# Decoder layer on one core: the barrier at the end of cross-attention without GpSimd's drain

## The chip, the cores and the metric

One core of a Trainium2 chip runs the whole layer as one program. The metric is the program's device time in microseconds (us); lower is better. TensorE does matrix products, VectorE, ScalarE and GpSimd do elementwise work, SyncE and ScalarE start plain DMA transfers, and GpSimd starts the indirect ones (scatters, and sums into rows of a tensor in memory). In the profile the engines are PE (PEld for its weight loads), DVE, ACT, POOL and SP. A q behind a name (POOLq) is the engine's sequencer, the part that reads the instruction stream, waits and branches; it can be further on in the stream than the engine itself.

## The reference, cut to what matters

```python
x = x + mamba2(layernorm(x), ...)                       # x is 32 x 100 x 256, float32
x = x + cross_attention(layernorm(x), ctx, ctx, mask)   # 16 heads of 16, ctx is 32 x 361 x 256
xf = layernorm(x).reshape(-1, 256)                      # 3200 tokens
topk_scores, topk_idx = top_k(xf @ Wg, 2)               # 2 of 8 experts
combine[n, topk_idx] = softmax(topk_scores)
eo = einsum('enh,ehc->enc', silu(einsum('nc,ech->enh', xf, W1)), W2)   # hidden 512
x = x + einsum('ne,enc->nc', combine, eo)
```

## The kernel before

The program has three blocks, one after the other: `mamba_block` (all 32 sequences), `cross_block` (attention, one sequence after the other) and `expert_block` (57 blocks of 128 rows, sorted by expert). In each block every engine has a stream of its own, ordered by hand and held together by semaphores. A block ends in a barrier over all five engines. It is made by `nc.Block()`, and its instructions carry the line of the `with` that opens the block's function: L73, L775 and L1824.

Routing runs along with attention. The class `Routing` works in groups of four sequences: layernorm into `rows` (`normalize`, L1720), transposes (`turn`, L1627), gate product (`gate`, L1636), the two best experts (`top`), a rank for each row among its expert's rows (`rank`, L1649 to L1653) and the target position `pos` (`positions`, L1772). Then GpSimd scatters the rows into the tensor `slots` (`slot_scratch` in memory) with one indirect DMA for 100 rows of 258 floats (`scatter`, L1690), two for each sequence. Groups 0 to 6 are finished in `cross_block`; group 6's eight scatters are the last that GpSimd does there. Group 7 has three sequences and group 8 one: their last steps stand at the head of `expert_block`, in this order:

- DVE: `top(7)`, `ranks_copy(7)`, `positions(7)`, the same for group 8, then the table of blocks (L2062 to L2087), which says for each block of 128 rows its expert and its first row.
- POOL: `scatter(7)` (six transfers) and `scatter(8)` (two), each behind `pos`.
- SP: loads of the weights `w_f` of experts 0 and 1 (L1889, 2048 KB each); those of experts 2 to 7 wait for the fifth block's rows.
- ACT: waits until every scatter has landed (L1984) and for the table, then loads the rows `x` of blocks 0 to 4 (L1990).
- PE: transposes `x` (L1925), first product (L1936), transposes (L1946), second product (L1956).

After that each block's result `y` is added into `out` by an indirect DMA with a sum (L2040). The sequences' attention results stand in `out` before: SP stores each (L946, L955), and at the end of `cross_block` waits for all of these stores and for the last of the split weights (L957), ahead of its own barrier DRAIN. The x load of block b waits for the sum of block b - 10 (`RING` is 10, `AHEAD` 5).

Of the kernel before, what the change touches and what calls it, by code (L numbers as in the profile page):

```python
# [765 lines left out]
def cross_block(nc, x_res, x_out, constants, routing, split, key_turn, query_turn):  # L766
# [8 lines left out]
    with ExitStack() as ctx:  # L775
# [109 lines left out]

            return type(m) is not int or 0 <= 2 * m + p + k < SEQS

        block = ctx.enter_context(nc.Block())

        @block.sync  # L890
        def _(sp):
# [1229 lines left out]
def build_decoder(nc, t, acc):  # L2121
    slots = nc.dram_tensor("slot_scratch", (SLOTS, ROW), F32).ap()
    split = nc.dram_tensor("split_scratch", (EXPERTS, 4, P, WPIECE), F32).ap()
    key_turn = nc.dram_tensor("key_turn", (2, 2, D, CP), F32).ap()
    query_turn = nc.dram_tensor("query_turn", (2, 2, D, L), F32).ap()
    with ExitStack() as outer:
        routing = Routing(nc, outer, slots, acc, t)
        with ExitStack() as ctx:
            x_res = ctx.enter_context(nc.sbuf_tensor("x_res", [L, SEQS, D], F32))
            cross_constants = CrossConstants(nc, ctx, t)  # L2130
            mamba_block(nc, x_res, t, cross_constants, routing)
            cross_block(nc, x_res, acc[0:TOKENS, :].rearrange("(s l) d -> s l d", l=L), cross_constants, routing, split,
                        key_turn, query_turn)
        expert_block(nc, routing, slots, acc, split)
# [74 lines left out]
```

How the kernel before makes its waits and increments, by code:

```python
def wait_before(eng, cell, waits):  # L48
    for s, v in waits:
        eng.wait_ge(s, v)
    eng.memset(cell, 0.0)
# [175 lines left out]
        @block.sync  # L229
# [10 lines left out]
                (dt_bias[:], t["dt_bias"].partition_broadcast(L)),  # L240
                (upto[:], t["upto"]), (after[:], t["after"]),
            ]
            for dst, src in loads:
                sp.dma_start(dst, src).then_inc(w_loaded, 16)
            sp.dma_start(d_skip[0:HEADDIM, :], t["d_even"].partition_broadcast(HEADDIM)).then_inc(w_loaded, 16)
            sp.dma_start(d_skip[HEADDIM:P, :], t["d_odd"].partition_broadcast(HEADDIM)).then_inc(w_loaded, 16)
            sp.dma_start(ones[:], t["ones"]).then_inc(w_loaded, 16)
            for g in range(1, GROUPS):
                sp.wait_ge(x_loaded, 16 * g)
                sp.dma_start(x_res[:, g * GROUP:(g + 1) * GROUP, :],
                             x_view[:, g * GROUP:(g + 1) * GROUP, :]).then_inc(x_loaded, 16)
            later.load(sp)
# [2 lines left out]
        @block.tensor  # L256
        def _(pe):
            pe.wait_ge(first_loaded, 16 * FIRST)
            def head_half(g, k):
                pe.wait_ge(v_norm, g + 1)
                if g >= 2 and k == 0:
                    pe.wait_ge(v_cb, (g - 2) * GROUP + GROUP)
                elif g or k:
                    pe.wait_ge(act_u, KD * g + k)
                for b in range(GROUP):
                    last = pe.transpose(norm_t[:, b * L:(b + 1) * L], normed[:, b, k * P:(k + 1) * P], ident[0:L, 0:L])
                last.then_inc(pe_norm_t, 1)
```

## Time and profile before

| | us |
|---|---|
| median of three runs | 1264.16 |
| lowest and highest | 1263.1, 1266.99 |
| the profiled execution's own time | 1267.57 |
| its span (first to last instruction) | 1265.8 |
| mean granted TensorE clock | 0.958 of full speed |

Starts in the profile are counted from the span's first instruction. Attention ends and the expert block begins a little after 1000 us. "Idle before" names how long an engine did nothing ahead of an instruction, and what ended that. Waits that a sequencer does appear under POOLq, SPq and so on.

### The profile page before, as it was taken

The numbers are of one execution on the slowest core, as the hardware profiler recorded it, in microseconds if no ns is written. First come the engines' busy times: TensorE is split into PE (matmuls) and PEld (weight loads), VectorE is DVE, ScalarE is ACT, GpSimd is POOL, SyncE is SP. The second block draws the span as 40 slices with busy tenths as digits, with TensorE's granted clock in tenths as the row PEclk, the third lists the DMA queues.
The fourth block names the chain that finished last, engine by engine and source line by source line (L and its number), as shares of the span: only waits on it lengthen the run. The fifth ranks groups of instructions, "written<-read, shape, count | busy, mean of one in ns | idle before, by whom it ended". The sixth has DMA issues, their size and how long they took to land. (4 is left out here: it accounts for less than half of the span.)

```text
span 1265.8 us, 28065 instructions
## 1 busy us (share of the span) xinstructions
PE 1157.5 (91%) x9931; PEld 944.0 (75%) x9931; DVE 832.3 (66%) x2718; ACT 598.5 (47%) x1234; POOL 407.6 (32%) x352
## 2 busy tenths in 40 slices
PE   4899999999967999999999999999999628999995
PEld 2566667766655888888888888888888426899994
DVE  5788888888645677777677686776777432444442
ACT  2665667656522445545445455455545212444441
POOL 1134344343441022113224233133231521444443
PEclk9899999999976999999999999999999958999998
DMA  4899980000027877886867977877966369444442
GB/s 133 188 198 197 204 174 1 1 1 1 1 69 165 203 168 196 213 195 188 230 154 199 241 183 209 197 185 205 231 173 159 96 236 386 79 81 76 77 74 32
DMA packets 171453, 189.92 MB, mean 150 GB/s; under 512 B 56553, under 2 KB 158902, under 8 KB 171318
## 3 DMA queue, kind: packets, MB, share of 16 engines
q1 hardware_dynamic: 150806, 166.50, 53.1%
q0 software_dynamic: 12304, 14.10, 6.9%
q10 hardware_dynamic: 8208, 7.53, 2.2%
q8 instruction: 83, 1.36, 0.5%
q14 instruction: 52, 0.43, 0.1%
HBM read 123.66 MB, written 91.09 MB: 170 GB/s over the span
## 5 line engine op out<-in xcount | busy, mean ns | idle before, releaser
L1374 DVE CUSTOM_DVE_ANT_0 scored<-psum_c,bias_row 100x362 f32<-100x362 f32 x512 | 263.4, 534 | 89.6 <-PE psum_c L1031 80.0
L1220 ACT ACTIVATE probs<-psum_c 121x800 f32<-121x800 f32 (+1 forms) x192 | 160.9, 838 | 75.2 <-PE psum_c L1056 75.2
L1031 PE MATMUL psum_c<-keys,queries 96*100 96x362 f32 x512 | 177.1, 375 | 8.8 <-DMA queries<-query_turn 7.3
L1052 PE MATMUL psum_c<-queries,keys 96*121 96x256 f32 (+1 forms) x768 | 160.6, 290 | 0.0
L296 PE MATMUL psum_m<-u_t,w_in 128*128 128x400 f32 x320 | 129.0, 538 | 8.6 <-DVE acc L543 8.6
L2040 POOL DMA_INDIRECT out<-y,x x57 | 88.2, 1547 | 144.1 <-DMA out<-y,x 113.0
L1056 PE MATMUL psum_c<-shift,shift_w 116*121 116x400 f32 (+1 forms) x384 | 133.4, 348 | 0.8 <-DVE shift L1383 0.8
L1052 PEld LDWEIGHTS psum_c<-queries,keys 96*121 96x121 f32 (+1 forms) x768 | 129.9, 184 | 1.7
L1031 PEld LDWEIGHTS psum_c<-keys,queries 96*100 96x100 f32 x512 | 83.0, 167 | 47.2 <-DVE row_max L1374 27.2
L1293 POOL TENSOR_TENSOR ctx_lo<-ctx_raw,ctx_hi 128x724 fp32r<-128x724 f32 x32 | 55.9, 1748 | 170.6 <-ACT ctx_hi L1184 170.6
L543 DVE SCALAR_TENSOR_TENSOR acc<-psum_m,conv_w,acc 128x396 f32<-128x396 f32 x144 | 88.6, 625 | 25.8 <-ACT acc L408 22.1
L2101 DVE TENSOR_TENSOR h_lo<-psum_f,h_hi 128x512 fp32r<-128x512 f32 x57 | 39.4, 692 | 92.1 <-ACT h_hi L2011 92.1
L1298 POOL TENSOR_TENSOR rstd_c<-var_eps_c,neg_half_c 100x1 f32<-100x1 f32 x32 | 17.8, 557 | 247.4 <-DVE var_eps_c L1340 247.4
L296 PEld LDWEIGHTS psum_m<-u_t,w_in 128*128 128x128 f32 x320 | 59.6, 202 | 47.2 <-DVE acc L543 12.3
L1956 PE MATMUL psum_f<-w_f,h_hi 128*128 x456 | 94.3, 292 | 0.1
L1073 PE MATMUL psum_c<-probs,val 121*32 121x100 f32 (+1 forms) x3072 | 92.6, 253 | 0.1
L1936 PE MATMUL psum_f<-w_f,x_hi 128*128 x228 | 89.0, 432 | 1.9 <-issue 1.4
L1073 PEld LDWEIGHTS psum_c<-probs,val 121*32 121x32 f32 (+1 forms) x3072 | 64.4, 110 | 30.5 <-issue 30.1
L472 POOL TENSOR_TENSOR mix<-rows,cb 100x800 f32<-100x800 f32 x32 | 60.2, 1881 | 74.0 <-ACT rows L441 44.8
L1196 ACT CAST k_hi<-psum_c 128x362 fp32r<-128x362 f32 x64 | 29.5, 462 | 108.7 <-PE psum_c L966 106.9
L1690 POOL DMA_INDIRECT slot_scratch<-rows,pos x64 | 65.4, 1022 | 31.4 <-issue 17.2
L1956 PEld LDWEIGHTS psum_f<-w_f,h_hi 128*128 128x128 f32 x456 | 74.6, 191 | 0.3 <-issue 0.3
(222 smaller groups left out, 2636.0 us busy)
## 6 DMA issues: line engine op xcount, KB each, us to landing
keys<-key_turn SPq DMA_DIRECT2D x96, 362.0 KB, 5.6
slot_scratch<-in_empty SPq DMA_DIRECT2D x3, 8643.0 KB, 94.1
w_f<-split_scratch SPq DMA_DIRECT2D x8, 2048.0 KB, 18.0
key_turn<-k_hi SPq DMA_DIRECT2D x32, 362.0 KB, 4.9
key_turn<-k_lo SPq DMA_DIRECT2D x32, 362.0 KB, 6.3
ctx_raw<-in_ctx_t SPq DMA_DIRECT2D x32, 361.0 KB, 6.4
queries<-query_turn SPq DMA_DIRECT2D x192, 50.0 KB, 6.2
ws_raw<-in_w SPq DMA_DIRECT2D x16, 512.0 KB, 6.8
```

The source lines that it names most:

```text
L296: last = pe.matmul(proj(g, k), w_in[:, d, cols:cols + P], u_t[g % 2][:, d, :], start=d == 0, stop=d == KD - 1)
L543: dve.scalar_tensor_tensor(a[:, :, back:], src[:, :, 0:L - back], conv_w[:, c, TAPS - 1 - back:TAPS - back], a[:, :, back:], ALU.mult, ALU ...
L1031: pe.matmul(psum[0:L, KV + (h + 1) % 2, 0:CP], queries[p][:, r, j * L:(j + 1) * L], keys[p][:, r, :], start=True, stop=True).then_inc(pe_m ...
L1052: pe.matmul(out[:, QW * j:QW * (j + 1)], keys[p][:, 2 * g + j, cols], queries[p][:, 2 * g + j, :], start=j == 0, stop=False)
L1056: last = pe.matmul(score_pairs(out), shift_w[:, g, cols], shift[p][:].rearrange("k (j l) -> k j l", j=2), start=False, stop=True)
L1073: last = pe.matmul(psum[VW * j:VW * (j + 1), O, g * L:(g + 1) * L], val[p][0:rows, c, HG * g + j, :], probs[g // 2][0:rows, c, at_col:at_c ...
L1220: act.activation(probs[pr][0:rows, c, :].rearrange("p (a b) -> p a b", b=2 * L), score_pairs(psum[0:rows, first:first + 2, :].rearrange("p ...
L1374: dve.tensor_tensor_reduce(out=scored[h % 2][:], in0=psum[0:L, KV + (h + 1) % 2, 0:CP], in1=bias_row[:], scale=1.0, scalar=-3e38, op0=ALU. ...
L1690: pool.indirect_dma_start(self.slots, bass.IndirectOffsetOnAxis(ap=self.pos[i][:, at:at + 1], axis=0), self.rows[i][:, at // 2, at % 2, :] ...
L1936: last = pe.matmul(psum[:, HID + b % 2, :], a[b % 2][:, d, :], w[:, e, d, :], start=d == 0 and a is x_hi and w is w1_hi, stop=d == KD - 1 ...
L1956: last = pe.matmul(psum[:, Y + b % 2, 0:D], a[b % 2][:, c, :], w[:, e, c, :], start=c == 0 and a is h_hi and w is w2_hi, stop=c == KH - 1 ...
L2040: pool.indirect_dma_start(acc, bass.IndirectOffsetOnAxis(ap=x[b % RING][:, D:D + 1].bitcast(I32), axis=0), y[b % YRING][:], None, compute_ ...
```

## The change

The block of attention is opened with a flag. The instructions of all engines that do work stay as they are and stand in the same order; only the barrier of L775 is built differently. GpSimd's DRAIN is gone: its stream goes from the last scatter to the EVENT_SEMAPHORE that waits for gather. The other four engines keep a DRAIN, and what it did with semaphores (wait until release is 0, raise gather) is done by an EVENT_SEMAPHORE of its own right behind it. The barriers of L73 and L1824 are as before.

```diff
@@ cross_block
-        block = ctx.enter_context(nc.Block())
+        block = ctx.enter_context(nc.Block(no_gpsimd_drain=True))
```

## Rows read from the trace of the kernel before

**Rows 1.** The page, part 1 and slices 2:

```profile
PE 1157.5 (91%) x9931; PEld 944.0 (75%) x9931; DVE 832.3 (66%) x2718; ACT 598.5 (47%) x1234; POOL 407.6 (32%) x352
PE   4899999999967999999999999999999628999995
```

**Rows 2.** Windows: stretch, us, busy time of engines, granted clock, DMA share, GB/s:

```profile
1004.50:1014.40 9.90, 0.00 (x0) 0.00 (x0) 0.31 (x2) 0.00 (x0) 4.08 (x4) 0.61 0.17 50
...
1014.40:1017.70 3.30, 2.09 (x14) 1.72 (x14) 2.17 (x24) 0.61 (x3) 0.00 (x0) 0.50 0.61 180
1017.70:1028.20 10.50, 0.75 (x5) 0.58 (x5) 6.57 (x34) 1.69 (x3) 8.27 (x8) 0.50 1.02 385
...
1034.30:1044.30 10.00, 6.64 (x18) 4.78 (x19) 1.28 (x3) 1.72 (x4) 0.00 (x0) 0.51 0.69 229
1044.30:1070.00 25.70, 19.96 (x129) 16.97 (x128) 8.51 (x16) 8.12 (x17) 5.27 (x4) 0.96 1.04 397
1070.00:1250.00 180.00, 178.09 (x1216) 161.29 (x1215) 80.69 (x151) 72.63 (x150) 78.55 (x52) 0.98 0.48 83
```

**Rows 3.** The barrier's instructions, L775: durations in ns, first and last start:

```profile
L775 POOLq EVENT_SEMAPHORE  x2: 17/17/17, 1014.2 to 1014.3; - x2
L775 ACTq DRAIN  x1: 493/493/493, 1002.7 to 1002.7; - x1
L775 PEldq DRAIN  x1: 1210/1210/1210, 1003.3 to 1003.3; - x1
L775 POOLq DRAIN  x1: 10630/10630/10630, 1003.5 to 1003.5; - x1
L775 DVEq DRAIN  x1: 375/375/375, 1004.5 to 1004.5; - x1
L775 SPq COMPARE_BRANCH  x1: 38/38/38, 1005.2 to 1005.2; - x1
L775 SPq DRAIN  x1: 7/7/7, 1005.3 to 1005.3; - x1
```

**Rows 4.** Timeline of POOL, 1003 to 1030: start, us, what:

```profile
1004.37 1.26 POOL L1690 DMA_INDIRECT slot_scratch<-rows,pos  x1 [0.23 <-issue]
1005.93 0.98 POOL L1690 DMA_INDIRECT slot_scratch<-rows,pos  x1 [0.31 <-issue]
1007.22 0.99 POOL L1690 DMA_INDIRECT slot_scratch<-rows,pos  x1 [0.30 <-issue]
1008.51 0.99 POOL L1690 DMA_INDIRECT slot_scratch<-rows,pos  x1 [0.30 <-issue]
1017.76 0.99 POOL L1690 DMA_INDIRECT slot_scratch<-rows,pos  x1 [8.26 <-DVE pos L1772]
1019.05 0.99 POOL L1690 DMA_INDIRECT slot_scratch<-rows,pos  x1 [0.30 <-issue]
...
1027.18 0.99 POOL L1690 DMA_INDIRECT slot_scratch<-rows,pos  x1 [0.30 <-issue]
```

**Rows 5.** Timelines of SP, DVE, ACT and PE, and L1984's row:

```profile
1014.39 0.93 SPq L1889 DMA_DIRECT2D w_f<-split_scratch  x2
1014.47 0.06 DVE L53 MEMSET idle_r<- 100x1 f32 x1 [9.66 <-PEq L775]
1025.40 0.20 DVE L2087 SCALAR_TENSOR_TENSOR table<-first,steps_r 1x57 int32<-1x57 f32 x1
L1984 ACTq EVENT_SEMAPHORE  x1: 38/38/38, 1031.2 to 1031.2; - x1
1032.18 4.59 ACTq L1990 DMA_DIRECT2D x<-slot_scratch  x5
1034.35 0.66 PE L1925 MATMUL psum_f<-ident_r,x 128*128 128x128 f32 x2 [14.51 <-DMA x<-slot_scratch]
1038.99 0.79 PE L1936 MATMUL psum_f<-w_f,x_hi 128*128 x1 [0.53 <-ACT x_hi L1999]
```

**Rows 6.** L1690, the scatters, in the whole program and at 1017 to 1030:

```profile
L1690 POOL DMA_INDIRECT slot_scratch<-rows,pos x64: 984/988/1388, 599.3 to 1027.2; - x64
  issue: 17.2, 62
DMA to landing us min/median/max: 2.7/6.2/8.5
L1690 POOL DMA_INDIRECT slot_scratch<-rows,pos x8: 988/988/1278, 1017.8 to 1027.2; - x8
```

**Rows 7.** The barriers of L73 and L1824:

```profile
L73 POOLq EVENT_SEMAPHORE  x2: 17/17/17, 360.7 to 360.7; - x2
L73 POOLq DRAIN  x1: 656/656/656, 359.5 to 359.5; - x1
L1824 POOLq DRAIN  x1: 6810/6810/6810, 1258.7 to 1258.7; - x1
```

**Rows 8.** Waits, 1036 to the end: engine, line, waited for, total, times, longest:

```profile
ACT x_hi L1999 <- DMA out<-y,x: 18.9, 4, 6.9
```

## The prediction

> **What bounds the kernel now.** The page first [rows 1]: PE is busy for 91% of the span, and in the 40 slices its digit is 9 nearly everywhere. There are only a few dips, and the one at the 33rd slice (6, then 2, then 8) is where attention ends and the experts begin. So what counts is not an engine's total but how long PE is kept from work in that dip. The windows show it cut in pieces [rows 2]: from 1004.5 to 1014.4 us PE, PEld and ACT do nothing at all and DVE 0.31 us; only POOL works, 4.08 us. Then come small routing steps, and PE's real work begins at 1034.35 [rows 5]. After 1070 PE is busy for 178.09 of 180 us: there the time cannot shrink, it can only start earlier.
>
> What holds everybody from 1004.5 to 1014.4 is the barrier [rows 3]. ACT's DRAIN ends at about 1003.2, PE's at 1003.3 + 1.2 = 1004.5, DVE's at 1004.9, SP's at 1005.35. POOL's begins at 1003.5 and takes 10.63 us, to 1014.1; gather is read at 1014.2 and release given at 1014.3. DVE's row says what its 9.66 us of idleness waited for: L775 [rows 5]. The leader is thus the last by 14.1 - 5.35 = 8.8 us. Its engine issued the last scatter of group 6 from 1008.51 to 1009.50 [rows 4], so 5.6 us of those 10.63 come before that scatter has been issued, and 4.6 us after it.
>
> **What the change removes.** It takes POOL's DRAIN away, 10.63 us, and nothing that does work. The two pieces of it have different covers. POOL's sequencer stood at the DRAIN at 1003.5, while four scatters, begun at 1004.37 to 1008.51, were still to be issued by its engine [rows 4]: I read from this that a sequencer instruction there does not wait for the engine's queue unless it is a DRAIN. Without it gather reaches 4 when SP arrives, 1005.35, and from the DRAIN's end to release took 0.2 us in the profile, so release is at about 1005.5. It moves by 8.8 us.
>
> **What it adds.** The other four engines' DRAIN is split in a DRAIN and an EVENT_SEMAPHORE. A barrier semaphore instruction takes 17 ns [rows 3]; only SP's is on the path: under 0.1 us. I leave it in rounding.
>
> **What of the 8.8 us arrives.** After release the chain in the profile is: DVE's top, rank and positions of group 7, the first scatter at 1017.76, eight scatters, their landing, x loads, PE. From release to the first scatter are 17.76 - 14.3 = 3.4 us; moved, `pos` is there at about 1009.0. But the engine of POOL still issues group 6's last scatter until 1009.50, and between two scatters lie 0.30 us [rows 4], so the next can begin at 1009.80. The new wait is POOL's own queue, 0.8 us later than `pos`. The first scatter of group 7 moves from 1017.76 to 1009.80: **7.96 us**. This is the main term.
>
> From there all moves together. The eight scatters go from 1017.76 to 1027.18 + 0.99 = 1028.17, which is 10.4 us, and would end at 1020.2. The last lands when ACT's wait at L1984 ends, 1031.2, or 4.0 us after the start of that scatter at 1027.18; moved, 1023.2. ACT's loads go from 1032.18 to 1024.2, PE's start from 1034.35 to 1026.4 [rows 5]. Two other inputs must not be later. The table is ready at 1025.60 [rows 5], 5.6 us ahead of L1984; it depends on DVE alone and moves by the full 8.8. The weights of experts 0 and 1 start at release (1014.39) and PE's first product is at 1038.99 [rows 5], to come at about 1031; even at the busy DMA engines' 385 GB/s [rows 2] their 2 x 2048 KB and 12 scatters of about 100 KB take 5.4 MB / 385 GB/s = 14 us from 1005.6, so 1020.
>
> **What can be lost on the way.** First, DVE beside POOL. DVE's work on group 7, 2.17 us in 1014.4 to 1017.7, had a resting POOL beside it [rows 2]; now three scatters of group 6 are issued in that time. A scatter takes 988 ns mostly, 1388 at most in the whole program [rows 6], so three of them can lose 0 to 1.2 us. The nearest rows: the eight of group 7 and 8 ran beside 6.57 us of DVE [rows 2] and took 10.4 us instead of 8 x 0.99 + 7 x 0.30 = 10.0. That is 0.4 us for 6.57, hence 0.1 to 0.2 for 2.17. I take 0.2. By the Trainium skill (SBUF — State Buffer, "SBUF: two separate sides") a VectorE instruction in a two-port mode or with two SBUF inputs locks GpSimd out of a shared port pair, so that it cannot write descriptors; the trace's largest stretching is 0.4 us, and by that rule taken at its full width POOL would lose the 2.17 us that DVE is busy, and the sum would be 5.8.
>
> Second, DMA traffic. The weight loads used to begin after group 6's scatters were gone; now they run beside four of them. Nobody waits for those but L1984, at 1023.2. The last scatter, which is waited for, starts 12.8 us after the weight loads' start in the profile (1027.18 - 1014.39) and would start 13.6 us after it now (1019.2 - 1005.6), with 0.4 MB more ahead of it, 1 us at 385 GB/s. That is even: 0. The bounds are landings of 2.7 and 8.5 us [rows 6] against the 4.0 of this one: a gain of 1.3 or a loss of 4.5.
>
> Third, the clock: it is 0.50 of full speed through the routing steps, 0.51 in PE's first 10 us and 0.96 after [rows 2]. PE rests some 15 us before its first block in either kernel, so the slow start stays. No gain, no loss.
>
> From PE's first block on nothing differs but the start: also the stretch from 1044 to 1070, where loads of 6 experts saturate the DMA engines (share 1.04) and ACT waits 18.9 us for sums [rows 2, 8], since those loads are triggered by the fifth block's rows and move with them. The last barrier stays, with POOL's DRAIN of 6.81 us [rows 7].
>
> **The sum.** 7.96 - 0.2 = 7.8 us. Against the profiled execution's own time: 1267.57 - 7.8 = 1259.8. That execution was 3.4 us above the median of the runs, without any sign that this lies at the barrier; the median gives 1264.16 - 7.8 = **1256.4 us**.
>
> **Rivals.**
>
> *The sequencer waits for its engine after all* (8%). If POOL's EVENT_SEMAPHORE is taken only when the scatters before it have been issued, release is at about 1009.6 and moves by 4.7. `pos` comes 3.4 later, at 1013.0, POOL is free, and everything moves by 4.7: 1259.5. For it: other barriers don't show a long POOL queue at all, at L73 POOL's DRAIN takes 0.66 us [rows 7]. Against it: the DRAIN's start at 1003.5, 5 us before the last scatter ahead of it began [rows 3, 4].
>
> *The landing takes the gain back* (10%). Twelve scatters and 4 MB of weights share the DMA engines, and the last scatter lands after 8.5 us, the maximum [rows 6], not 4.0. That leaves 7.8 - 4.5 = 3.3 us: 1260.9. A landing of 6.2, the median, would leave 5.6. For it: the DMA engines were full in 1017.7 to 1028.2 (share 1.02) [rows 2]. Against it: they were so for the scatters that landed in 4.0 too. The Trainium skill (DMA: Bandwidth & Descriptors, "Issuing engines are not separate DMA queues") says that transfers of all issuers interleave on the same 16 engines; it agrees with the direction, and gives no size.
>
> *The change does not take effect* (4%): something else than the DRAIN, say the last scatters' landing, holds the leader. No instruction is left for that in POOL's stream. 1264.2.
>
> *Slower* (3%). POOL's store of prepared transfers fills up, since the DRAIN that used to empty it is gone, and each of the eight scatters waits for an older one's landing. At 4.0 us each instead of 1.29 the eight take 32 us instead of 10.4, so 21.6 - 7.8 = 13.8 us are lost: 1278. It decides from a spacing of (10.4 + 11.6) / 8 = 2.75 us on, where the loss is 3.8 us, 0.3%. Against it: in all 64 scatters the gaps put down to "issue" are 17.2 us for 62, 0.28 each [rows 6], though landings took up to 8.5 us, so that six were on their way; now it is three or four.
>
> **How the numbers follow.** The sum as it stands, with a shift between 7 and 8.8 us, gets 75%: its own range is 1255 to 1257.5 with no noise, and 1 us more on either side for the spread of the median (runs from 1263.1 to 1266.99). Bounds: the full 8.8 without POOL's queue gives 1255.4, less 1.4 of spread 1254.0. Upwards the first rival (1259.5) and the milder half of the second lie inside; 1260.3 leaves out its bad half, no effect and slower, some 12%, and with spread below 5% more. A measurement of this kernel tells 0.3% from nothing, that is 3.8 us. Faster by more: the sum 75, the first rival 6 of its 8, the second 5 of its 10, makes 86%. Within: 2 + 5 + 4 = 11%. Slower: 3%.
>
> **What would show it.** L775 without a POOL DRAIN; its POOL EVENT_SEMAPHOREs at about 1005.5 while scatters of group 6 are still being issued; group 7's first scatter 0.3 us behind group 6's last, its wait put down to issue and not to `pos`; eight scatters in 10.4 us; L1984's wait ending about 4 us after the last one's start; PE's first L1925 at about 1026.4 and the stage after it with the same windows. I am wrong if release comes at 1009.6 (first rival), if L1984 comes over 6 us after the last scatter (second), if gaps between scatters grow beyond 0.3 us (slower), or if the saturated stretch behind PE's start is longer than the 25.7 us it takes now.

## The result and the profile after

| | before | changed |
|---|---|---|
| median, us | 1264.16 | 1253.48 |
| lowest and highest of five runs | 1262.21, 1266.99 | 1252.81, 1257.91 |
| profiled execution, its span | 1267.57, 1265.8 | 1257.91, 1256.1 |
| mean granted clock | 0.958 | 0.963 |

The ratio is 0.9919, 95% interval [0.9901, 0.9937]: 10.2 us faster, from 8.0 to 12.5. The forecast was 7.8 us less, 1256.4, with 1254.0 to 1260.3 as its range. The direction and the mechanism came out as forecast; the median lies 0.5 us below the range. Of the five executions of the changed kernel the profiled one was the slowest and had the lowest granted clock (0.963; the other four 0.968 to 0.973).

The barrier's instructions in the changed kernel (durations in ns, first and last start in us), to be read beside [rows 3]:

```profile
L775 PEldq EVENT_SEMAPHORE  x2: 51/51/51, 1004.3 to 1005.3; - x2
...
L775 POOLq EVENT_SEMAPHORE  x2: 17/17/17, 1005.2 to 1005.3; - x2
...
L775 PEldq DRAIN  x1: 1212/1212/1212, 1003.0 to 1003.0; - x1
...
L775 SPq DRAIN  x1: 7/7/7, 1005.1 to 1005.1; - x1
```

There is no POOL DRAIN; gather is read at 1005.2, right behind SP's DRAIN. The four extra EVENT_SEMAPHOREs, one for each other engine, take 17 to 51 ns. POOL's timeline in the changed kernel, beside [rows 4]:

```profile
1004.13 1.26 POOL L1690 DMA_INDIRECT slot_scratch<-rows,pos  x1 [0.23 <-issue]
1005.69 0.99 POOL L1690 DMA_INDIRECT slot_scratch<-rows,pos  x1 [0.30 <-issue]
...
1008.28 0.99 POOL L1690 DMA_INDIRECT slot_scratch<-rows,pos  x1 [0.30 <-issue]
1009.58 0.99 POOL L1690 DMA_INDIRECT slot_scratch<-rows,pos  x1 [0.30 <-issue]
...
1018.62 0.98 POOL L1690 DMA_INDIRECT slot_scratch<-rows,pos  x1 [0.30 <-issue]
```

The barrier was left at 1005.3 while three scatters ahead of it (1005.69, 1006.99, 1008.28) had not begun. Group 7's first scatter, at 1009.58, starts 1.30 us after group 6's last at 1008.28, where it started 9.25 us after it. Its wait is "issue", not `pos`, which was there at 1008.6. The other engines, beside [rows 5], and the windows, beside [rows 2]:

```profile
1005.41 1.00 SPq L1889 DMA_DIRECT2D w_f<-split_scratch  x2
1008.40 0.16 DVE L1772 CAST pos<-pos_f 100x6 int32<-100x6 f32 x1
L1984 ACTq EVENT_SEMAPHORE  x1: 38/38/38, 1022.7 to 1022.7; - x1
1023.65 4.59 ACTq L1990 DMA_DIRECT2D x<-slot_scratch  x5
1025.85 0.66 PE L1925 MATMUL psum_f<-ident_r,x 128*128 128x128 f32 x2 [14.94 <-DMA x<-slot_scratch]
```

```profile
1005.40:1008.60 3.20, 1.86 (x14) 1.60 (x14) 2.14 (x22) 0.59 (x3) 2.30 (x3) 0.75 0.78 190
1009.50:1019.80 10.30, 0.75 (x5) 0.58 (x5) 6.07 (x26) 1.69 (x3) 7.90 (x8) 0.50 1.01 394
1025.80:1035.80 10.00, 6.67 (x23) 4.88 (x24) 1.27 (x3) 1.98 (x5) 0.00 (x0) 0.57 0.70 235
1035.80:1061.50 25.70, 19.52 (x126) 16.64 (x125) 8.50 (x16) 7.86 (x17) 5.47 (x4) 0.94 1.04 397
```

These are, in order, the stretch from release to `pos`, the eight scatters, PE's first 10 us and the 25.7 us behind them. DVE and POOL now work side by side behind the barrier (2.14 and 2.30 us), the PE start moved from 1034.35 to 1025.85, and the saturated stretch behind it holds nearly the same work (PE 19.52 us, before 19.96) in the same 25.7 us.

### The profile page after: what moved, and what is told of

Read it like the earlier page. It is cut to its first block and busy times, and to the rows that moved or that the text cites. A ratio compares the mean times of both kernels' runs of the same rounds, so it can differ in the third digit from the quotient of the medians.

```text
span 1256.1 us, 28068 instructions
## 1 busy us (share of the span) xinstructions
PE 1155.3 (92%) x9931; PEld 941.9 (75%) x9931; DVE 832.1 (66%) x2718; ACT 598.8 (48%) x1234; POOL 407.5 (32%) x352
## 5 line engine op out<-in xcount | busy, mean ns | idle before, releaser
L1690 POOL DMA_INDIRECT slot_scratch<-rows,pos x64 | 65.1, 1017 | 23.4 <-issue 17.4
```

What stands on the lines that cost most here:

```text
L1690: pool.indirect_dma_start(self.slots, bass.IndirectOffsetOnAxis(ap=self.pos[i][:, at:at + 1], axis=0), self.rows[i][:, at // 2, at % 2, :] ...
```

## The experiments

The runs were made in three groups (e1 to e4, e5 to e8, e9 to e12), each on one chip and beside runs of the kernel before on that chip. These are the stages of every profile, in us, as differences of starts. The columns run through attention's last store (L955), group 6's last scatter, group 7's first and the last of all (L1690), x loads 0, 12 and 18 (L1990), end of span.

```
                  to last   to g6  to g7 8 scat- to x   x0 to  x12 to x18 to span
                  store     last   first ters    load 0 x12    x18    end
before            1002.62   5.89   9.25  9.42    5.01   43.06  20.55  169.97  1265.8
e2_before_again   1003.17   5.90   9.25  9.41    4.35   42.87  18.95  170.05  1263.9
e11_before_third  1000.87   5.89   9.25  9.41    5.00   42.92  20.58  169.71  1263.6
after             1002.39   5.89   1.29  9.04    5.03   42.84  20.33  169.28  1256.1
e1_after_again    1002.39   5.89   1.29  9.41    5.09   42.55  18.97  169.89  1255.5
e10_after_third   1002.80   5.89   1.29  9.05    5.21   43.19  18.98  169.88  1256.3
e3_landed         1003.83   5.89   6.56  9.41    4.41   42.98  20.58  169.94  1263.6
e4_issued         1003.42   5.89   4.92  9.41    4.83   42.80  20.12  170.07  1261.5
e6_moved          1001.81  10.81   1.29  9.35    3.73   42.59  20.56  170.21  1260.4
e7_weights_later   999.17   5.89   1.29  9.05    3.73   46.00  21.19  169.85  1256.2
e8_warm           1006.02   5.89   1.29  9.05    5.75   42.27  21.84  169.93  1262.1
e9_pos_late       1006.30   5.89   4.20  9.42    3.74   42.81  20.55  169.98  1262.9
e5_all_three      1003.51   5.89   1.29  9.05    5.11   42.64  20.40  167.33  1255.2
e12_all_three     1003.92   5.89   1.29  9.05    5.46   42.93  18.97  167.51  1255.0
```

The stretch "to g7 first" answers to the change exactly: 9.25 in three profiles of before, 1.29 in three of the changed kernel.

**What the drain waits for (e3, e4).** The flag stays as in the changed kernel, and GpSimd's stream gets a wait of its own in front of the barrier: for the landing of all scatters issued so far (e3), or for their issue alone (e4).

```diff
 # e3_landed, at the end of attention's GpSimd stream
+            pool.wait_ge(routing.placed[0], 16 * 4 * UNITS)
+            pool.wait_ge(routing.placed[1], 16 * 3 * UNITS)
 # e4_issued, at the same place
+            pool.memset(p_idle[:], 0.0).then_inc(p_issued, 1)
+            pool.wait_ge(p_issued, 1)
```

> The drain stays away, but GpSimd waits by semaphores for the landing of all scatters issued in attention. If the drain's 4.6 us behind the last issue are the landing itself, release stays at 1014.3 and the time is that of before, 1264. If the drain has a cost of its own (at the last barrier SyncE sees the last sum landed at 1262.7 and the drain ends at 1265.5), landing is 2.7 to 3.4 us after the last scatter's start at 1008.5, release at about 1011.9, and 2.4 us are gained: 1261.8.

> The drain stays away, but a tiny memset stands behind the last scatter in GpSimd's engine and its sequencer waits for it, so that release waits for the issue of the scatters alone. Release then comes at about 1009.9, the positions of group 7 at 1013.3, and its first scatter moves by 4.4 us against before: 1259 to 1260. If the issue of the scatters were what bounds the changed kernel whatever the barrier does, the first scatter would still start at 1009.8 and the time be that of the changed kernel, 1254.

| | median, us | before beside it | ratio, interval |
|---|---|---|---|
| e3_landed | 1263.33 | 1266.19 | 0.9974 [0.9958, 0.9990] |
| e4_issued | 1261.11 | 1266.19 | 0.9964 [0.9946, 0.9981] |

POOL in e3, and its barrier rows; then POOL in e4:

```profile
1009.72 0.99 POOL L1692 DMA_INDIRECT slot_scratch<-rows,pos  x1 [0.30 <-issue]
1016.28 0.99 POOL L1692 DMA_INDIRECT slot_scratch<-rows,pos  x1 [5.57 <-DVE pos L1774]
L775 POOLq COMPARE_BRANCH  x1: 41/41/41, 1012.5 to 1012.5; - x1
L775 POOLq EVENT_SEMAPHORE  x2: 17/17/17, 1012.7 to 1012.8; - x2
```

```profile
1009.31 0.99 POOL L1694 DMA_INDIRECT slot_scratch<-rows,pos  x1 [0.30 <-issue]
1010.30 0.12 POOL L1330 MEMSET p_idle<- 100x1 f32 x1
1014.23 0.99 POOL L1694 DMA_INDIRECT slot_scratch<-rows,pos  x1 [3.82 <-DVE pos L1776]
```

In e3 the last scatter is issued until 1010.71 and all have landed by 1012.5, 1.8 us later. In the kernel before, the same scatter landed 1.8 us after its issue too (1009.50 to 1011.26 in the trace), but the DRAIN ended 4.6 us after the issue (1014.13, [rows 3, 4]), 2.8 us later than a wait for the landing would have. The gaps from group 6's last scatter to group 7's first split the gain: waiting for nothing 1.29, for the issue 4.92, for the landing 6.56, with the DRAIN 9.25. That is 3.63 us for the engine's queue, 1.64 for the landing and 2.69 for what the DRAIN takes beyond it, 7.96 together.

**The drain with less in front of it (e6).** This is the kernel before, drain included, but group 6's last four scatters are issued behind the barrier.

```diff
 # attention, last sequence, GpSimd
                     routing.power(pool, 8)
-                    routing.scatter(pool, 6, range(4, UNITS))
 # expert block, head of GpSimd's stream
+            routing.scatter(pool, last - 2, range(4, UNITS))
             for q in (last - 1, last):
```

> The drain stays as it was before, but the last four scatters of group 6 are issued at the head of the expert block instead of in front of the drain. Theory (the drain costs what is queued in front of it, and about 4.6 us behind the last issue): the last scatter ahead of it is issued at 1003.2, drain ends at about 1007.8, release at 1008.0; the four scatters then run from 1008.2 to 1013.2, positions of group 7 are there at 1011.4, its first scatter starts at 1013.4 and moves by 4.4 us: 1261 to 1262 on a chip where before has 1266. The rival (the drain is a fixed 10.6 us from where the sequencer meets it): first scatter not earlier than 1017.8, time as before.

The median is 1263.14 beside 1265.67, ratio 0.9977 [0.9961, 0.9993]. Barrier and POOL:

```profile
L775 POOLq EVENT_SEMAPHORE  x2: 17/17/17, 1007.7 to 1007.8; - x2
L775 POOLq DRAIN  x1: 4960/4960/4960, 1002.7 to 1002.7; - x1
```

```profile
1002.74 0.58 POOL L1680 TENSOR_TENSOR rstd_r<-var_eps_r,neg_half_r 100x1 f32<-100x1 f32 x1 [0.39 <-DVE var_eps_r L1707]
1008.69 1.04 POOL L1689 DMA_INDIRECT slot_scratch<-rows,pos  x1 [5.37 <-POOLq L775]
...
1013.91 0.99 POOL L1689 DMA_INDIRECT slot_scratch<-rows,pos  x1 [0.30 <-issue]
```

The drain takes 4.96 us here, not 10.63: it is no fixed cost from where the sequencer meets it. Group 7 starts 12.1 us after attention's last store (1013.91 - 1001.81) instead of 15.1, and 7.2 in the changed kernel. It gains 3.0 us where 4.4 were expected. Some 0.6 us of the difference come at the drain, which ended 4.3 us after `rstd_r` (until 1003.32), the last instruction ahead of it, and not 4.6 us after the last scatter; 0.7 come behind the barrier, where the first scatter began 0.9 us after release, not 0.2, for which no run shows a reason.

What the DRAIN waits for behind the queue is not settled by these runs. The traces give the following, in us, to two decimals:

| | last work on GpSimd ended | its last transfer landed | DRAIN ended | after the work | after the landing |
|---|---|---|---|---|---|
| before, L73 (no transfer of GpSimd's so far) | 360.05 | none | 360.12 | 0.07 | - |
| before, L775 | 1009.50 | 1011.26 | 1014.15 | 4.65 | 2.89 |
| e6, L775 | 1003.32 | 1004.92 | 1007.66 | 4.34 | 2.74 |
| e4, last barrier | 1256.18 | 1258.28 | 1261.24 | 5.06 | 2.96 |
| e8, last barrier | 1256.76 | 1259.06 | 1261.82 | 5.06 | 2.76 |

With indirect transfers ahead of it the drain ends 4.3 to 5.1 us after the engine's last instruction in these rows, 2.7 us and more after the landing. At the last barrier it ended 5.05 or 5.06 us after the last sum's issue in eleven of the twelve profiles that have this drain (5.21 in e6), while the landings came 2.10 to 2.30 us after that issue where the trace has them: its end does not move with the landing there. "Landing and 2.8 us more" is one way to add it up, a fixed time behind the last issue is another. The last barriers of the twelve profiles speak for the second; e6 speaks for the first, as its DRAIN ended 2.74 us behind the landing but 5.30 behind the last scatter's issue (2.89 and 4.65 in before). What is shown is that the landing is over 2.7 to 3.0 us before the DRAIN is, and that a semaphore wait for it lets the barrier go that much earlier.

**Is `pos` close behind POOL's queue (e9, e1)?** Ten memsets are put on DVE in front of `top` of group 7 in the changed kernel.

```diff
+            for tile in (*y, *x_lo, *h_lo, past, shifted):
+                dve.memset(tile[:].bitcast(F32), 0.0)
             routing.top(dve, last - 1)
```

> The changed kernel with ten memsets of tiles that aren't used yet on DVE between the barrier and the top of group 7, 2 to 4 us in all, call it d; nothing else is altered. If the next bound behind the barrier is GpSimd's queue (group 6's last scatter ends at 1009.3) with the positions of group 7 some tenths of a us ahead of it, the first scatter of group 7 moves by d less those tenths, and its wait is put down to the positions: with d = 3 it starts near 1012 and the time is 2 to 3 us above the changed kernel's. If the positions had much more room than that, the time would not move.

```profile
1009.52 1.09 DVE L2047 MEMSET y<- 128x256 f32 x4 [1.04 <-PEq L775]
...
1012.75 0.44 DVE L2047 MEMSET shifted<- 1x456 f32 x1
1013.13 0.15 DVE L1734 MAX8 best<-gates 100x8 f32<-100x8 f32 x1
```

```profile
1016.39 0.99 POOL L1690 DMA_INDIRECT slot_scratch<-rows,pos  x1 [3.21 <-DVE pos L1772]
```

The memsets take 3.6 us (1009.52 to 1013.13), and the first scatter comes 2.9 us later against its predecessor (4.20 instead of 1.29). The missing 0.7 us are the slack of `pos`, the time by which it was ready before POOL's queue let the scatter begin. The median is 1261.51 beside 1265.89, ratio 0.9961 [0.9946, 0.9976]; the changed kernel had 1259.05 in the same group, so 2.5 us are lost, as expected. A repetition of the changed kernel, e1, gave the same test from the other side: PE's DRAIN took 2.17 us instead of 1.21, release was at 1006.0 and `pos` came only at 1009.26, and the scatter began at 1009.58 all the same.

```profile
L775 POOLq EVENT_SEMAPHORE  x2: 17/17/17, 1005.9 to 1006.0; - x2
...
L775 PEldq DRAIN  x1: 2165/2165/2165, 1003.5 to 1003.5; - x1
```

```profile
1009.58 0.99 POOL L1690 DMA_INDIRECT slot_scratch<-rows,pos  x1 [0.30 <-DVE pos L1772]
```

**Do the weight loads delay the landing (e7)?** This is the changed kernel, but SP loads experts 0 and 1 only when all scatters have landed.

```diff
+            for i in range(2):
+                sp.wait_ge(routing.placed[i], routing.all_placed(i))
             for e in range(2):
                 load_weights(e)
```

> The changed kernel, and SyncE holds the loads of the weights of experts 0 and 1 back until all scatters have landed, so that the scatters have the DMA engines to themselves. If weight loads delay the landing that ScalarE waits for, it comes 2.7 us after the start of the last scatter instead of 4.1 to 4.5: the x loads start 1.5 us earlier. Expert 0's weights then come 9 us after that, 1021 + 9 = 1030, about when PE wants them (1030.4 less 1.5), so that at most 1 us is lost: time equal to the changed kernel's within 1.5 us. If landing is set by something else than that traffic, x load 0 stays at 1023.6 to 1024.1 and the time is up to 2 us worse.

```profile
1015.41 0.99 POOL L1690 DMA_INDIRECT slot_scratch<-rows,pos  x1 [0.30 <-issue]
L1986 ACTq EVENT_SEMAPHORE  x1: 38/38/38, 1018.2 to 1018.2; - x1
1018.23 0.93 SPq L1889 DMA_DIRECT2D w_f<-split_scratch  x2
1019.14 4.59 ACTq L1992 DMA_DIRECT2D x<-slot_scratch  x5
1026.19 0.66 PE L1927 MATMUL psum_f<-ident_r,x 128*128 128x128 f32 x2 [18.37 <-DMA x<-slot_scratch]
```

The landing takes 2.8 us from the last scatter's start, instead of 4.1 (1018.62 to 1022.7) in the changed kernel: the weight traffic costs the scatters 1.3 us, in the kernel before as well as in the changed one. e6 and e9 agree: there the last scatter starts 15 and 16 us after the weight loads, not 13, and x load 0 follows it after 3.7 us as in e7. What I had not weighed is the next transfer: the x rows, issued 0.9 us behind the weights, need 7.1 us until PE has them (1019.14 to 1026.19) instead of 2.2, and x load 12 comes 46.0 us after x load 0 instead of 42.9. From the last scatter to x load 12 that is 1.8 us lost. The median is 1261.03 beside 1265.67, ratio 0.9962 [0.9944, 0.9980]; on the same chip the changed kernel had 1259.05 in the next group, and the intervals overlap, so that a loss of 2 us, where at most 1.5 were expected, fits but is not shown by the times alone.

**What the half clock costs (e8).** Ninety transposes without use are put on PE in the changed kernel, between routing and the first block.

```diff
+        WARM = 90
+            for _ in range(WARM):
+                pe.transpose(psum[:, XT, 0:P], routing.ident[:], routing.ident[:])
             pe.wait_ge(v_table, TABLE)
```

> The changed kernel with 90 transposes without use on PE between the routing's last product and the first block's rows, to see what the half clock in PE's first 10 us costs. If PE were what bounds those 10 us, they hold 6.5 us of PE work at 0.56 of the clock, 3 us of which would go: 1251 where the changed kernel has 1254. If that work is hidden (the stretch behind it is bounded by sums that land late beside the weight loads, 6 us of PE idle there), the gain is taken back in that stretch and the time stays within 1 us. If the 90 last longer than to 1025.9 they delay the first block, and the time is worse.

```profile
1014.50 11.44 PE L1919 MATMUL psum_f<-ident_r 128*128 128x128 f32 x90
1030.26 0.41 PE L1928 MATMUL psum_f<-ident_r,x 128*128 128x128 f32 x2 [4.32 <-DMA x<-slot_scratch]
1033.62 0.66 PE L1928 MATMUL psum_f<-ident_r,x 128*128 128x128 f32 x2 [2.95 <-DVE x_lo L2097]
1034.81 0.79 PE L1939 MATMUL psum_f<-w_f,x_hi 128*128 x1 [0.53 <-ACT x_hi L2002]
```

This is inconclusive for its question. The transposes ended 4.3 us before the first block's rows came: the first L1928 ran at 0.41 us, but the next at 0.66 again, and the first products are as slow as ever (0.79 us). Neither outcome that was expected (1251, or the changed kernel's time within 1 us) can be told from it. The median is 1260.46 beside 1265.67, ratio 0.9948 [0.9929, 0.9967]; the profile has attention 3.6 us later than the changed kernel's first one, and I can't say why.

**The other two barriers (e5, e12).** The flag `no_gpsimd_drain=True` is set at L73 and L1824 as well.

> The changed kernel, and the drain of GpSimd is gone at the other two barriers as well. At the last one the sums' landing is waited for by SyncE already (1262.7 in the profile of before), while the drain ends at 1265.5. Theory A (the drain has a cost of its own behind the landing): the span ends 2.6 us earlier than in the changed kernel, and nothing changes at the first barrier, where GpSimd's drain of 0.66 us is over before VectorE's: 1251 where the changed kernel has 1254 on its chip, ratio to before 0.990 instead of 0.992. Theory B (the drain is only the landing): no difference to the changed kernel.

> No GpSimd drain at any of the three barriers, a second time, as the fastest version so far: ratio to before 0.9909 then. Its last stretch ended 2.3 to 1.7 us earlier than the changed kernel's. Expected 0.2% below the changed kernel of this chip, again.

| | median, us | before beside it | ratio, interval |
|---|---|---|---|
| e5_all_three | 1255.99 | 1265.67 | 0.9909 [0.9889, 0.9930] |
| e12_all_three_again | 1256.82 | 1265.89 | 0.9930 [0.9916, 0.9943] |

The last barrier in the changed kernel, then in e5:

```profile
L1905 SPq EVENT_SEMAPHORE  x1: 17/17/17, 1253.0 to 1253.0; - x1
...
L1824 POOLq EVENT_SEMAPHORE  x2: 17/17/17, 1255.9 to 1256.0; - x2
...
L1824 POOLq DRAIN  x1: 6822/6822/6822, 1249.1 to 1249.1; - x1
```

```profile
L1905 SPq EVENT_SEMAPHORE  x1: 17/17/17, 1254.7 to 1254.7; - x1
...
L1824 SPq EVENT_SEMAPHORE  x2: 17/17/17, 1255.0 to 1255.2; - x2
...
L1824 POOLq EVENT_SEMAPHORE  x2: 17/17/17, 1255.0 to 1255.1; - x2
```

SP sees the last sum landed at 1253.0, the drain ends at 1249.1 + 6.8 = 1255.9, 2.9 us later; without it the span ends 0.5 us after SP's wait. The stage from x load 18 to the end takes 167.3 and 167.5 us in the two profiles, and 169.3 to 169.9 in the three of the changed kernel, 2.3 us less on average. In e12's group the changed kernel has 1259.05 and this version 1256.82, 2.2 us less; their intervals overlap by little (0.9934 to 0.9943), and four of its five times lie below all five of the changed kernel's. It is the fastest version of its group.

**Repetitions (e1, e2, e10, e11).** These are the two kernels unaltered.

> The changed kernel once more, unaltered. Its first profile is 9.7 us shorter than the one of before: 7.9 at the first scatter of group 7, 0.4 more by the last of them, 0.4 more in the stretch where weight loads fill the DMA engines, 0.7 more in the last sums, 0.2 in attention. Theory A (the removed wait is worth 8.3 us up to the first block, and the rest is how transfers happen to land): release at 1005.3, the first x load at 1023.6 again within 0.3 us, while the later gains differ by several tenths; time 1252 to 1257. Theory B (the rest belongs to the change): the same 0.4 and 0.7 us come again within 0.1.

> The kernel of before once more, unaltered, as the measure of what two executions of one program differ by, stage by stage. Theory A: the barrier's rows come again within 0.1 us, the stretches behind it (1044 to 1070, the last sums) move by 0.3 to 1 us, total time 1262 to 1267. Theory B: they stand still within 0.1 us.

> The changed kernel a third time, unaltered, for what is still open: both comparisons gave a ratio of 0.9919, about 10 us, where the stages from attention's last store to the x loads give 8.0 to 8.5. If the rest is by chance of these executions (the start of the program up to attention's last store, 1002.4 to 1006.0 us in the profiles, and the half clock behind 1070), the stages show the same 7.96 us again, and the ratio may fall anywhere in 0.990 to 0.9945. If the rest belongs to the change, the ratio is 0.992 again, and some stage shows 1.5 us that it doesn't have in three profiles of before.

> The kernel of before a third time, unaltered, for the same question: its stages beside those of the two profiles so far. The stretch between the first and the thirteenth x load took 43.06 and 42.87 us in them, 42.84 and 42.55 in the changed kernel; the one to the nineteenth 20.55 and 18.95, against 20.33 and 18.97. If these differ by chance alone, the third falls among them.

| | median, us | before beside it | ratio, interval |
|---|---|---|---|
| e1_after_again | 1256.57 | 1266.19 | 0.9919 [0.9902, 0.9935] |
| e10_after_third | 1259.05 | 1265.89 | 0.9947 [0.9934, 0.9961] |
| e2_before_again | 1266.09 | 1266.19 | 1.0001 [0.9989, 1.0014] |
| e11_before_third | 1266.18 | 1265.89 | 1.0006 [0.9996, 1.0015] |

The changed kernel gains 10.7, 9.6 and 6.8 us by medians in three groups. The ratio of e10 lies just above the 0.990 to 0.9945 that were expected for chance, and its stages show the same 7.96 us, as they should then. The profiles say what differs between executions of one program: attention's last store comes anywhere from 999.2 to 1006.3 us (e7 and e9, with the same instructions ahead of it), and the stretch from x load 12 to 18 takes 19.0 or 20.5 us in either kernel. Its windows, in before and in e2:

```profile
1075.20:1095.80 20.60, 18.81 (x118) 16.57 (x118) 8.35 (x17) 8.70 (x18) 9.27 (x6) 0.92 0.46 82
```

```profile
1074.90:1093.90 19.00, 16.98 (x116) 15.20 (x117) 8.35 (x17) 8.59 (x18) 9.27 (x6) 1.00 0.49 90
```

This is nearly the same work, with a granted clock of 0.92 and 1.00. The slow form is in two of three profiles of before and in one of three of the changed kernel, 0.6 us between their averages, and these are too few to say whether the change has a part in it. Of the gains that the first pair of profiles seemed to show, 0.4 us in the eight scatters and 0.7 in the last stage, neither came in e1; only the scatters' came again in e10. That one is not chance. The eight take 9.41 or 9.42 us in all seven profiles in which `pos` was what the first of them waited for last, e1 among them, and 9.04 or 9.05 in six of the seven others; the seventh is e6 with its moved scatters (9.35). What they meet is shown by the sixth of the eight, in before and in the changed kernel:

```profile
1024.16 0.55 DVE L2081 TENSOR_TENSOR past<-ends,steps_r 1x399 f32<-1x399 f32 x1
1024.30 1.28 POOL L1690 DMA_INDIRECT slot_scratch<-rows,pos  x1 [0.30 <-issue]
```

```profile
1015.96 0.62 DVE L2085 TENSOR_REDUCE first<-past 1x57 f32<-1x456 f32 x1
1016.04 0.98 POOL L1690 DMA_INDIRECT slot_scratch<-rows,pos  x1 [0.30 <-issue]
```

In the fourteen profiles a scatter of these eight is stretched (to 1.06 or 1.28 us) when it starts with 0.19 us or more left of L2073 or L2081, comparisons of two tiles in SBUF, and never otherwise; those that start within the reductions L2075, L2077 and L2085 take their 0.99. In the changed kernel DVE is 0.7 us further on when the scatters start, and they fall on the reductions.

From the last store to the end the three of before take 262.2 us on average and the three of the changed kernel 253.4: 8.8 us, of which 7.96 stand in the one stage.

## Why the prediction was right and wrong, point by point

- **What bounds:** right. The barrier held all, and POOL was its last by 8.8 us; in the changed kernel release came at 1005.3 (forecast 1005.5).
- **The sequencer runs ahead of its engine:** right; it passed the barrier with three scatters to begin. The first rival, release at 1009.6, falls; e4 made it by hand and it costs 3.6 us against the changed kernel, 4.3 us better than before, as that rival had priced it (4.7).
- **The new wait is POOL's queue, 0.8 us behind `pos`:** right. The main term, 7.96, is what three pairs of profiles show, and the slack of `pos` was 0.7 in e9. One reading of the prediction is off, that 5.6 of the DRAIN's 10.63 us come before the last scatter was issued: they are 6.0 (1009.50 - 1003.5). The sum does not use it.
- **DVE beside POOL, 0.2 us lost:** mis-sized, and of the wrong sign. Group 6's scatters took as long as before (5.89 from the last store). The eight behind them took 9.04 or 9.05 in two of three profiles and 9.41 in the third: 0.4 us gained twice, nothing once, 0.2 on average. The prediction went by the share of time in which DVE is busy; what counts is which DVE instruction a scatter starts in. The shared-port rule of the Trainium skill (SBUF — State Buffer, "SBUF: two separate sides") is about VectorE instructions in a two-port mode or with two SBUF inputs. Taken over all of DVE's work it gave 2.2 us of loss, and 0 us of 2.14 were lost; for the stretched scatters the trace agrees with it, as L2073 and L2081 have two SBUF inputs (0.3 us at most).
- **DMA traffic, 0:** right in sum. The landing behind the last scatter, to x load 0, took 5.0, 5.1 and 5.2 us against 5.0, 4.35 and 5.0. Group 6's last scatter did land later beside the weight loads (6.6 us after its start, before 2.7), and nobody waited for it, as forecast. The second rival's mechanism exists (1.3 us in e7), but was in the kernel before as well. The slower rival did not show: all gaps between scatters stayed at 0.30.
- **From PE's first block nothing differs:** right within what two executions of one program differ by.
- **Where it failed: the spread.** The step is "1 us more on either side for the spread of the median", and with it the lower end, "1255.4, less 1.4 of spread". Both medians of the result rest on five executions that spread over about 5 us. The same forecast of 7.8 us met gains of 10.7, 9.6 and 6.8, and the changed kernel's own median was 1253.48, 1256.57 and 1259.05. That the scored one lies outside the range and the other two inside is luck of the executions. Drawn from these three groups, and so with hindsight, the ends should have been 3 us from the sum for this alone, 1253.4 to 1259.4.
- **The clock, "No gain, no loss":** the slow start stayed, as forecast (0.51 before and 0.57 now in PE's first 10 us), but the mean clock of whole executions was not weighed, and it goes with the spread. The changed kernel's three medians of 1253.48, 1256.57 and 1259.05 have median clocks of 0.970, 0.966 and 0.964. A straight line through its sixteen executions gives 0.60 us less for each 0.001 of mean granted clock, and one through 67 of the kernel before gives 0.67. By these lines 3.6 to 4.0 us of the 5.6 between the first and the third median go with the clock; that is an estimate. Some 0.002 of a higher mean belong to the change itself, since the 8 us that fell away stood at 0.61 [rows 2]. What gives one execution more clock than another no run shows. Of the executions of the kernel before in the result, only the profiled one has its clock on record (0.958).
- **The sum itself was about 1 us low:** the three gains (9.0 on average) and the stages (8.8) say so. Of this 0.2 is the DVE term and 0.2 the scatters' gain. The remaining 0.6 stand behind x load 12, where the granted clock was 0.92 or 1.00; that this comes by chance is argued from the repetitions, not shown. The other stages differ by 0.3 us at most and cancel.

## What to carry to other kernels

Look at the leader of a barrier with the instructions of the barrier's own line. A DRAIN on GpSimd waited here for everything that stood in its engine's queue and, with indirect transfers among it, ended 4.3 to 5.2 us after the last instruction, 2.7 to 3.0 us after the landing. Where the transfers are waited for later by a semaphore anyway, as here by ScalarE, it can go; even a plain wait for their landing at the same place was 2.7 us cheaper. When one such wait goes, ask for the next thing in the queue of that engine, which here was 0.7 us behind. And before a range is drawn around a sum, look at what executions of one program differ by: here it was more than a third of the gain.

## What the runs showed that was not expected

- The GpSimd drain ended 2.7 to 3.0 us after the last transfer ahead of it had landed, and at the last barrier at a fixed 5.05 to 5.06 us after that transfer's issue in eleven of twelve profiles. With no transfer of GpSimd's ahead (L73) it ended 0.07 us after the last instruction.
- A scatter is stretched by up to 0.3 us when it starts during one of two DVE instructions with two SBUF inputs, and not during reductions as long (1.28 against 0.98 us).
- With two 2048 KB loads issued 0.9 us ahead of it, a 129 KB row load took 7.1 us instead of 2.2 until PE had its data (e7).
- Attention's last store moves by 7.1 us between executions (999.2 to 1006.3), nearly as much as the change is worth.
